# First stage of a perceiver block: context features on two array halves, grouped values, step factors on GpSimd

### Which function is being tuned?

```python
def _L0_xattn_ref(x, context, context_mask, Wq, Wk, Wv, Wo):   # 16 heads of 16
    q = (x @ Wq).reshape(B, N, HEADS, hd).transpose(0, 2, 1, 3)
    k = (context @ Wk).reshape(B, M, HEADS, hd).transpose(0, 2, 1, 3)
    v = (context @ Wv).reshape(B, M, HEADS, hd).transpose(0, 2, 1, 3)
    scores = einsum('bhid,bhjd->bhij', q, k) * hd ** -0.5
    scores = where(context_mask, scores, -finfo.max)
    return einsum('bhij,bhjd->bhid', softmax(scores), v) ... @ Wo
# fourth layer, s4d: the "step factors" are functions of dt, A and C alone
    dtA = dt[:, None] * A          # complex, 128 x 64 per half
    dC = C * (exp(dtA) - 1.0) / A
    powers = exp(dtA[:, :, None] * arange(L))
```

### Which lines change?

Keys and values: the last 64 features of the two halves of the context are put on the two halves of the partitions, so that two matmuls of 64 rows, each on its half of the array and each for a bank of its own, take the place of two padded ones; the fill of the fourth layer's keys is changed alike. Values are filled in groups of four banks (two at the end) instead of one bank after each score, with two scores ahead of each half of a group. Step factors are computed on GpSimd, except two reciprocals, which VectorE does after head 0's maximum. The queries of heads 0 to 3 are moved into qst straight from q_hi and q_lo, later ones by way of memory. Zeros in kst are set on chip and the mask scratch has 3 rows instead of 16. The order of the loads changes: weights of the keys and the context come first, the small inputs of the step factors last.

```diff
-        rows_scratch = nc.dram_tensor("rows_scratch", [16, M], F32).ap()
+        rows_scratch = nc.dram_tensor("rows_scratch", [3, M], F32).ap()
...
-        ctxT = sb("ctxT", [P, 2, M], F32, prep)
+        ctxT = sb("ctxT", [P, 3, M // 2], F32, prep)
...
+            def load_context(to, i, done):
+
+                cs = slice(i * 512, (i + 1) * 512)
+                halves = A["ctxT"].rearrange("f (h t) -> f h t", h=2)
+                sp.dma_start(to[:, 0:2, cs], halves[0:P, :, cs]).then_inc(S(done), 16)
+                for half in range(2):
+                    sp.dma_start(to[C1 * half:C1 * (half + 1), 2, cs], halves[P:CD, half, cs]).then_inc(S(done), 16)
...
             def load_masks(s):
                 for par in range(2):
-                    sp.dma_start(kst[64 * par + 48:64 * par + 64, s, :].bitcast(F32), rows_scratch).then_inc(S("kmask_in"), 16)
+                    sp.dma_start(kst[64 * par + 48:64 * par + 51, s, :].bitcast(F32), rows_scratch).then_inc(S("kmask_in"), 16)
...
-            for s in range(STACKS - 1):
+            sp.wait_ge(S("stacks_set"), 3)
+            for s in range(STACKS):
                 load_masks(s)
-            sp.wait_ge(S("q_lo_ready"), 2)
-            for n, q in enumerate((q_hi, q_lo)):
-                move(q_scratch[n], q[:, :, :], "q_out")
...
+                    frm = (q_hi, q_lo)[part][f, 0, :] if h < 4 else q_scratch[part, f, h // 8, :]
+                    move(qst[b + HD * r:b + HD * (r + 1), h % 4, :], frm, f"q_in{h % 4}")
...
+            sp.wait_ge(S("q_lo_ready"), 2)
+            for h in range(2):
+                load_queries(h)
             sp.wait_ge(S("kv_low"), CH)
             for par in range(2):
                 load_stack(0, par)
-            sp.wait_ge(S("q_out"), 32)
-            sp.wait_ge(S("stacks_set"), 2)
-            for h in range(4):
+            for h in range(2, 4):
                 load_queries(h)
+            for n, q in enumerate((q_hi, q_lo)):
+                move(q_scratch[n], q[:, :, :], "q_out")
             for par in range(2):
                 load_stack(1, par)
...
+            def fill_k(i, m):
...
+                for half in range(2):
+                    nc.tensor.matmul(banks[half], wk[:, 0, m * P:(m + 1) * P], ctxT[:, half, cs], start=True, stop=False)
+                for half, rows_ in enumerate(halves):
+                    nc.tensor.matmul(banks[half], wk[rows_, 1, m * P:(m + 1) * P], ctxT[rows_, 2, cs], start=False, stop=True)\
+                        .then_inc(S("fill"), 1)
...
+            def fill_v(g, first):
+
+                units = [(i, b) for i, (group, b) in enumerate(V_UNIT) if group == g]
                 for u in range(2):
+                    for h, s in first[2 * u:2 * u + 2]:
+                        pe.wait_ge(S("s_free"), 8 * h + s + 1)
+                        scores(h, s)
+                    for i, b in units:
...
+                        for half in range(2):
+                            nc.tensor.matmul(bank(b + half)[:, u * D:(u + 1) * D],
+                                             ctxT[:, half, (2 * i + u) * P:(2 * i + u + 1) * P], wv[:, 0, :],
+                                             start=True, stop=False)
+                    for i, b in units:
+                        for half, rows_ in enumerate(halves):
+                            last = nc.tensor.matmul(bank(b + half)[:, u * D:(u + 1) * D],
+                                                    ctxT[rows_, 2, (2 * i + u) * P:(2 * i + u + 1) * P], wv[rows_, 1, :],
+                                                    start=False, stop=True)
...
+            fill_v(0, ())
             for h in range(2):
                 pe.wait_ge(S(f"q_in{h}"), 64)
...
+            fill_v(1, first[0:4])
+            fill_v(2, first[4:8])
+            fill_v(3, first[8:10])
+            pe.wait_ge(S("m_ready"), 1)
+            pe.wait_ge(S("kv_high"), 2 * CH + 12)
+            max_row(0)
+            fill_v(4, first[10:12])
+            for h, s in first[12:]:
+                pe.wait_ge(S("s_free"), 8 * h + s + 1)
+                scores(h, s)
...
+            def keep_v(n):
...
+            for n in range(14):
+                keep_v(n)
                 if n == 7:
                     act.wait_ge(S("step_ready"), 1)
...
             send_max(0)
+            for n in range(14, 16):
+                keep_v(n)
...
+            nc.gpsimd.memset(kst[:, :, :].bitcast(F32), 0.0).then_inc(S("stacks_set"), 1)
...
+            pool.wait_ge(S("dt_ready"), 1)
+            link(pt(a[:, one], dtb[:, :], Ar, ALU.mult))
...
-            low_keys(0, 3)
...
+            low_keys(0, 6)
...
+            low_keys(6, 16)
...
                     split_row(0, 0)
+                    dve.wait_ge(S("divisors"), 1)
+                    for v in (sw[:, 1, :, :], sw[:, 0, 1, :]):
+                        nc.vector.reciprocal(v, v).then_inc(S("divided"), 1)
```

More of the change, by code:

```diff
@@ L125, in perceiver_kernel @@
         ostage = sb("ostage", [P, 2, T], F32, ph1)
+        early = ExitStack()
+        sb("below_early", [P, 9240], F32, early)
+        maskb = sb("maskb", [P, 3, 32], F32, early)
+        s4 = sb("s4", [P, 4, DH], F32, early)
+        dtb = sb("dtb", [P, DH], F32, early)
+        sw = sb("sw", [P, 5, 2, DH], F32, early)
+        early.close()
         prep = ExitStack()
-        ctxT = sb("ctxT", [P, 2, M], F32, prep)
+        ctxT = sb("ctxT", [P, 3, M // 2], F32, prep)
         q_hi = sb("q_hi", [P, 2, T], F32R, prep)
@@ L192, in perceiver_kernel @@
         over_ctx = ExitStack()
-        ctxT2 = sb("ctxT2", [P, 2, M], F32, over_ctx)
+        ctxT2 = sb("ctxT2", [P, 3, M // 2], F32, over_ctx)
         over_ctx.close()
@@ L249, in perceiver_kernel @@
         bank = lambda b: PS[:, b, :]
+        chunk = lambda c: slice((c // 2 + CH // 2 * (c % 2)) * 512, (c // 2 + CH // 2 * (c % 2) + 1) * 512)
         at = lambda *tags: {tag: n + 1 for n, tag in enumerate(tags)}
@@ L301, in perceiver_kernel @@
         AHEAD = 2
-        V_BANK = [4 + n % 4 for n in range(9)] + [(4, 5, 7)[n % 3] for n in range(1, 8)]
+        V_GROUP = [(4, 6), (4, 6), (4, 6), (4,), (4,)]
+        V_UNIT = [(g, b) for g, banks in enumerate(V_GROUP) for b in banks]
         def gu_of(n):
@@ L339, in move @@
                 sp.dma_start(to.bitcast(F32), rows_.bitcast(F32)).then_inc(S(done), 16)
-            sp.dma_start(x[:, :, :], A["x"].rearrange("(t p) d -> p t d", p=P)).then_inc(S("x_in"), 16)
[L342 to L359, removed]
@@ new lines, in load_context, with load_weight @@
+            def load_context(to, i, done):
[4 more added lines that the diff above has]
+                    sp.dma_start(to[C1 * half:C1 * (half + 1), 2, cs], halves[P:CD, half, cs]).then_inc(S(done), 16)
+            def load_weight(to, name, done):
+                sp.dma_start(to[:, 0, :], A[name][0:P, :]).then_inc(S(done), 16)
+                for half in range(2):
+                    sp.dma_start(to[C1 * half:C1 * (half + 1), 1, :], A[name][P:CD, :]).then_inc(S(done), 16)
@@ new lines, in _ @@
+            load_weight(wk, "L0_xattn_Wk", "wk_in")
+            load_context(ctxT, 0, "ctxT_in0")
+            sp.dma_start(x[:, :, :], A["x"].rearrange("(t p) d -> p t d", p=P)).then_inc(S("x_in"), 16)
+            load_context(ctxT, 1, "ctxT_in1")
+            sp.dma_start(ident[:, :], A["ident"]).then_inc(S("wq_in"), 16)
+            sp.dma_start(wq[:, :, :], A["L0_xattn_Wq"].rearrange("(k p) d -> p k d", p=P)).then_inc(S("wq_in"), 16)
+            sp.dma_start(mku[:, :], A["ctx_mask"].rearrange("(p j) -> p j", p=P)).then_inc(S("mku_in"), 16)
@@ new lines, in _ @@
+            load_context(ctxT, 2, "ctxT_in2")
+            load_context(ctxT, 3, "ctxT_in3")
+            load_weight(wv, "L0_xattn_Wv", "wv_in")
+            for half in range(2):
+                ns, ds = slice(NS * half, NS * (half + 1)), slice(DH * half, DH * (half + 1))
+                sp.dma_start(dtb[ns, :], A["L1_xattn_log_dt"][ds].partition_broadcast(NS)).then_inc(S("s4_in"), 16)
+                for n, name in enumerate(("A_reT", "A_imT", "C_reT", "C_imT")):
+                    sp.dma_start(s4[ns, n, :], A[name][:, ds]).then_inc(S("s4_in"), 16)
@@ L386, in load_queries @@
                 for r, part in enumerate((0, 1, 0)):
-                    move(qst[b + HD * r:b + HD * (r + 1), h % 4, :], q_scratch[part, f, h // 8, :], f"q_in{h % 4}")
-                sp.dma_start(qst[b + 48:b + 62, h % 4, :].bitcast(F32), rows_scratch[2:16, 0:T])\
-                    .then_inc(S(f"q_in{h % 4}"), 16)
+                    frm = (q_hi, q_lo)[part][f, 0, :] if h < 4 else q_scratch[part, f, h // 8, :]
+                    move(qst[b + HD * r:b + HD * (r + 1), h % 4, :], frm, f"q_in{h % 4}")
+                if h < 4:
+                    sp.dma_start(qst[b + 48:b + 49, h % 4, :].bitcast(F32), rows_scratch[2:3, 0:T])\
+                        .then_inc(S(f"q_in{h % 4}"), 16)
             def gather_head(h):
@@ L432, in load_weights @@
```

(168 more changed lines are left out.)

63 lines of the change are left out of this document (3 added, 60 removed).

### What did one profiled run look like?

How to read it: one execution, slowest core, us unless ns; L and a number is a source line. 1 busy time by engine, 2 the same in 40 slices (tenths; PEclk the granted TensorE clock), 3 DMA queues, 4 the chain that set the end, 5 groups by cost and what they waited for, 6 DMA issues and landing times.

```text
span 805.0 us, 10463 instructions
## 1 busy us (share of the span) xinstructions
PE 598.2 (74%) x3609; PEld 415.2 (52%) x3614; DVE 522.4 (65%) x1003; ACT 367.1 (46%) x627; POOL 227.8 (28%) x165
## 2 busy tenths in 40 slices
PE   3968899999998995694424695755904947479997
PEld 1447666666665662382312332323604636369997
DVE  1674378887777752389734479999588261356776
ACT  2412366666555664022212475665633203256664
POOL 3000000699800000250810000444040000059996
PEclk9989899999999998697655698887965989569999
DMA  7979106547465321703240000000000594000000
GB/s 191 153 86 139 18 12 77 66 57 89 58 79 67 94 77 41 256 15 99 82 139 18 1 0 0 1 1 0 1 0 0 195 421 193 0 2 1 2 1 15
DMA packets 33571, 55.25 MB, mean 69 GB/s; under 512 B 13128, under 2 KB 28232, under 8 KB 31312
## 3 DMA queue, kind: packets, MB, share of 16 engines
q1 hardware_dynamic: 33456, 54.56, 31.0%
q10 hardware_dynamic: 64, 0.03, 0.0%
HBM read 38.55 MB, written 1.31 MB: 50 GB/s over the span
## 4 chain that ended last, share of the span: by engine, by line
DVE 28%; PE 16%; issue 5%; ACT 4%; POOL 3%; DVEq 0%; ACTq 0%; POOLq 0%
DVE y L1574 5%; DVE EB L1616 4%; POOL prod L1228 3%; PE PS L808 3%; PE PS L819 2%; DVE euc L1738 2%; DVE h_part L1722 2%; DVE hw L1739 2%; ACT h_part L996 2%; PE PS L905 1%; DVE euc L1737 1%; PE PS L676 1%; DVE m L1578 1%; DVE zT L1580 1%; PE PS L865 1%
## 5 line engine op out<-in xcount | busy, mean ns | idle before, releaser
L1363 DVE TENSOR_REDUCE mxp<-PS 128x1 f32<-128x1024 f32 x128 | 151.2, 1219 | 45.8 <-PE PS L570 45.3
L987 ACT ACTIVATE prob<-PS 128x512 f32<-128x512 f32 x256 | 139.0, 595 | 78.2 <-PE PS L578 77.6
L578 PE MATMUL PS<-qst,kst 128*128 128x256 f32 x512 | 92.6, 301 | 10.9 <-DMA qst<-rows 8.0
L578 PEld LDWEIGHTS PS<-qst,kst 128*128 128x128 f32 x512 | 74.7, 189 | 47.6 <-ACT prob L987 30.8
L570 PE MATMUL PS<-kst,qst 128*128 128x512 f32 x256 | 76.8, 418 | 9.4 <-DVE k_lo L1306 7.2
L1245 POOL TENSOR_TENSOR AM<-AM,EB 128x4096 f32<-128x4096 f32 x4 | 35.4, 8854 | 126.2 <-ACT EB L1082 126.2
L595 PE MATMUL PS<-prob,vst 128*17 128x256 f32 x1024 | 68.1, 384 | 0.9 <-ACT prob L987 0.9
L905 PE MATMUL PS<-z_part,gu_part 128*128 128x256 f32 x432 | 63.0, 299 | 5.6 <-POOL gu_part L1255 5.6
L905 PEld LDWEIGHTS PS<-z_part,gu_part 128*128 128x128 f32 x432 | 57.3, 202 | 6.5 <-issue 6.0
L1574 DVE MAX8 y<-Asc 128x8 f32<-128x128 f32 x256 | 50.9, 276 | 8.4 <-ACT Asc L1057 8.4
L570 PEld LDWEIGHTS PS<-kst,qst 128*128 128x128 f32 x256 | 43.8, 192 | 21.0 <-issue 11.1
(11 more groups left out here) (334 smaller groups left out, 1091.1 us busy)
## 6 DMA issues: line engine op xcount, KB each, us to landing
kst<-k_hi SPq DMA_DIRECT2D x32, 256.0 KB, 6.6
gup<-in_gupT_dram SPq DMA_DIRECT2D x4, 2048.0 KB, 24.0
kst<-k_lo SPq DMA_DIRECT2D x16, 256.0 KB, 8.4
down<-in_downT_dram SPq DMA_DIRECT2D x4, 1024.0 KB, 26.0
ctxn<-in_ctx_dram SPq DMA_DIRECT2D x1, 3072.0 KB, 12.0
ctxT<-in_ctxT_dram SPq DMA_DIRECT2D x4, 512.0 KB, 5.7
opart<-ostage SPq DMA_DIRECT2D x128, 16.0 KB, 2.1
ctxT<-in_ctxT_dram SPq DMA_DIRECT2D x1, 2048.0 KB, 11.8
```

Of the source, the lines that this page charges most:

```text
L578: last = nc.tensor.matmul(bank(4 + j % 2)[:, u * T:(u + 1) * T], kst[:, h // 2 % STACKS, (2 * j + u) * P:(2 * j + u + 1) * P], qst[:, h % ...
L987: nc.scalar.activation(prob[:, i % BUFS, :], bank(4 + i % 2), ACT.Exp, scale=HD ** -0.5)\
L1363: nc.vector.reduce_max(mxp[:, n, s:s + 1], PS[:, 2 * (s % 2):2 * (s % 2) + 2, :].rearrange("p a b -> p (a b)"), AX).then_inc(S("s_free"), 1)
```

### What were the times without the change?

| what | value |
| --- | --- |
| time, median of 3 runs | 809.29 us (808.7 to 809.77) |
| the profiled execution's own time | 807.04 us |
| its span in the trace | 805.0 us |
| mean granted TensorE clock, share of full speed | 0.872 |
| busy: TensorE matmuls, VectorE, ScalarE, GpSimd | 598.2, 522.4, 367.1, 227.8 us |
| key stack piece of 256 KB, issue to landing (median over the span) | 8.4 us (low keys), 6.6 us (high keys) |

### What happened to the run time?

The kernel now needs 2.3% less time.

The changed kernel takes 790.88 us (median of 4 runs, 785.04 to 793.79) where the kernel before took 809.23 us (4 runs, 808.7 to 809.77). The ratio is 0.9772 with a 95% interval of 0.9745 to 0.98: faster, by about 18.4 us. The profiled execution is the quickest of the four (785.04 us, span 783.0 us against 805.0 us before), so differences between the two traces add up to 22.0 us and not to 18.4. The four runs of the new kernel also scatter over 9 us, and those of the old one here over 1 us; but seven runs of the old kernel, taken beside four of the experiments, scatter over 7 us (804.57 to 811.46).

The account below looks back on a forecast made before the run. Transfers and low keys, then TensorE's value matmuls and scores, were taken to bound the stretch before the loop. Its start was put at 70 us, saving some 26 us: 809.3 - 26 = 783 us, range 774 to 793.

Parts of the forecast that it names:

- What bounds the stretch: Ahead of the attention loop: until 52.4 us late queries, stack and low keys; then to 95.5 us TensorE's value matmuls and scores.
- first stack from 24 us, first score near 39 us: Before the loop: first key stack starts near 24 instead of 32 us, two queries ahead of it; first score near 39.
- The context should arrive a few microseconds earlier: First loads: the context comes a few microseconds earlier, since the small step-factor loads move behind it.
- The loop is unchanged: Attention loop: no saving counted there, since its next stack arrives in time.
- The second use of the split context hides behind VectorE: Second use of the split context: hidden behind VectorE, so it saves nothing.
- The strongest way to the other side: Serial half-array matmuls, 5 us group stalls and ScalarE waiting for GpSimd's angle reduction could return 28 us, leaving 811 us.

### Why was the prediction right, and where its sum went wrong?

The change is faster because TensorE works while it used to wait for the first key stack, and has less to do from there to the loop. 16.3 of the 22.0 us between the two traces are won by the loop's start, 95.5 to 79.2 us. With no values filled ahead of the first score the loop started at 87.8 us and the kernel took 798.9 us instead of 790.9: the largest single part of the gain (8.1 of 18.4 us), and one that both the start and the time show. With the step factors back on VectorE the start was 84.8 us and the time 797.1 us. With the last 64 features run as whole-array matmuls again, or with masks and queries moved as before, the start was 84.7 or 84.0 us, while the times (793.1 and 789.1 us) could not be told from 790.9. These parts overlap: 24.5 us taken one by one, 16.3 together, and with the step factors, the whole array and the old transfers all taken back at once the start was 91.0 us.

Point by point:

- The forecast was 783 us with a range of 774 to 793; 790.9 us lies inside, near the upper end. The saving was put at 26 us and measured at 18.4.
- What bounds the stretch was right: first transfers and low keys, then TensorE's value matmuls. With the transfers of before the first score waited 6.0 us for queries; with the step factors on VectorE the first value group waited 6.2 us for low keys.
- The step that failed is the term "first stack from 24 us, first score near 39 us". It measured 29.3 and 46.1 us. Two things had to end before the stack: the eighth low key, done at 27.8 us, and the transfers of two heads' queries, put ahead of it, which held the queue from 24.7 to 29.3 us. The queue ended last: in the kernel with a fourth query transfer per head put back the eighth low key was done at 26.4 us, and the stack still began at 29.1 us, right behind the queries. With the queries behind the stack, as before, it began at 26.8 us, as the eighth low key was done. From its first issue to the first score the stack then took 16.8 us, where 15 had been allowed. That is 7 of the 9 us by which the loop's start (70 forecast, 79.2 measured) was missed.
- The other 2 us: from first score to loop 31 us were forecast and 33.1 measured, 19.1 of them for values, 8.6 for scores, 0.6 for head 0's maximum row and 4.8 idle. The values lie within the 16 to 21 us forecast, but the row that these were read from does not give them: 32.8 us for 16 banks make 24.6 for 12 one after the other, or 18.5 with the half ones side by side. The scores had been put at 6 us. The reciprocals were counted at 2.7 us and took 2.56 by themselves. But TensorE then stood idle for 4.84 us, and for the next 4 us its granted clock was 0.50, the lower of its two levels: four score records took 2.35 us instead of 1.2. With the step factors on VectorE, and so with no reciprocals there, it stood idle for 2.2 and 0.4 us, the clock behind was 1.00, and the stretch was 29.1 us, 4.0 less.
- "The context should arrive a few microseconds earlier" held for its later pieces alone. The first key matmul runs at 9.4 us in both traces; two waits for the context, 3.0 us up to 17.5 us and 0.6 us up to 22.2 us, are gone. All six experiments keep the new order of the first loads, so what it is worth by itself was not tried.
- "The loop is unchanged" was wrong by 3.6 us in the good direction. TensorE's waits for the transfer of a head's maximum fell from 5.9 to 2.8 us, in the later heads. In the old loop's first 14 us the granted clock was 0.88, after the 2.1 us wait at its door; in the new one it was 1.00. One edit lies in the loop itself, and neither the forecast nor the list of changes has it: from the fifth head on, three transfers move a head's queries instead of four. With a fourth put back the loop took 216.7 us, but five other kernels with three took 215.4 to 217.1, so no effect of it is shown, and the cause of the 3.6 us stays open.
- "The second use of the split context hides behind VectorE" held. The stretch around it got 2.3 us shorter, but with the step factors on VectorE, and the second use split all the same, it did not; the cause is the meeting of VectorE and GpSimd told below.
- The strongest way to the other side, half-array matmuls one after the other, groups that stall and ScalarE waiting for GpSimd's angle reduction, did not occur. Half-array pairs ran at 1.7 times the speed, in the steady groups (46 to 66 us) TensorE had no recorded stall, and the angle reduction was done at 48.3 us, 7.2 us before ScalarE used it.

### What carries over to other kernels?

Look first for work that can be done in a wait whose end you can't move: four value banks ahead of the first score moved the loop's start by 8.6 us, more than any one change to what that score waits for (4.8 to 5.6 us). When several waits end within a few microseconds of each other, price each part of a change by what is then last, and expect less from all together than from their sum. A small operation put behind the one result that the next stage needs costs its own time and the slow return of the engine that it makes idle: 2.56 us of reciprocals cost TensorE 4.0 us here.

### What did the runs show of the hardware that was not expected?

TensorE's granted clock adds to what a short wait costs. The kernel with a fourth query transfer per head runs the same instructions as the changed one up to the loop. In its trace the low keys were done 1.4 us earlier and the first score came at the same 46.12 us, so TensorE waited 2.6 instead of 1.2 us. Busy time and clock of that kernel by stretch (PE, PEld, DVE, ACT, POOL, clock, DMA share, GB/s):

```profile
42.00:46.00 4.00, 1.51 (x11) 0.73 (x9) 0.00 (x0) 2.05 (x4) 3.62 (x5) 1.00 0.34 57
46.00:50.00 4.00, 3.88 (x10) 3.12 (x11) 2.35 (x2) 0.00 (x0) 0.79 (x2) 0.57 0.36 130
```

and of the changed kernel:

```profile
42.00:46.00 4.00, 2.91 (x16) 1.98 (x16) 0.00 (x0) 1.49 (x4) 3.58 (x6) 1.00 0.45 66
46.00:50.00 4.00, 3.88 (x21) 2.88 (x21) 2.36 (x2) 0.56 (x2) 2.02 (x4) 1.00 0.32 110
```

A mean of 0.57 lies close to the lower of the clock's two levels, 1.2 of 2.4 GHz: 10 records in those 4 us against 21, and the loop started 1.6 us later for keys that were ready earlier. The same happens in the fourth layer. There the turn from the first four heads to the next four took 24.4 us in the profiled execution of the changed kernel and 27.3 us in that of the kernel with whole-array matmuls put back, both with the same instructions in that place. The stretches of the latter,

```profile
538.20:542.20 4.00, 2.04 (x13) 1.04 (x11) 4.00 (x1) 1.05 (x2) 0.00 (x0) 1.00 0.00 0
542.20:546.20 4.00, 2.29 (x7) 2.29 (x8) 3.09 (x17) 1.07 (x2) 0.00 (x0) 0.60 0.00 0
546.20:550.20 4.00, 4.00 (x17) 3.88 (x17) 4.00 (x22) 0.59 (x1) 0.00 (x0) 0.54 0.01 2
```

have TensorE half idle and then some 7 us at a low clock, where the former had 0.98 to 1.00. So this turn moved the time by some 3 us for no reason in the change. In the four runs of the changed kernel the mean granted clock goes with the time (0.875 and 0.873 at 785.0 and 788.0 us, 0.866 and 0.862 at 793.7 and 793.8); that such turns make the whole 9 us scatter was not shown.

GpSimd and VectorE hold each other up by who begins first. Both multiply 128x2048 products at the same point of the second layer. Before:

```profile
353.82 4.55 POOL L1228 TENSOR_TENSOR prod<-qkv 128x2048 f32<-128x2048 f32 x1 [2.59 <-DVEq L1465]
354.13 6.39 DVE L1461 TENSOR_TENSOR prod<-qkv 128x2048 f32<-128x2048 f32 x1 [0.51 <-DVE sc L1456]
```

After:

```profile
333.11 2.29 DVE L1497 TENSOR_TENSOR prod<-qkv 128x2048 f32<-128x2048 f32 x1 [0.15 <-DVE sc L1492]
333.15 6.60 POOL L1322 TENSOR_TENSOR prod<-qkv 128x2048 f32<-128x2048 f32 x1 [2.59 <-DVEq L1501]
```

Where GpSimd began 0.3 us ahead, it took 4.6 us and VectorE's product 6.4 us; where VectorE began 0.04 us ahead, it took 2.3 us and GpSimd's product 6.6 us. The later one needs nearly what is left of the first and then its own time: 4.55 - 0.31 + 2.29 make 6.53 us (6.39 measured), 2.29 - 0.04 + 4.55 make 6.80 (6.60 measured). With the second order the stretch from the projection to the value products went from 41.1 to 38.8 us. All three traces with the step factors on VectorE (the kernel before and two of the experiments) have the first order, the five others the second; why VectorE starts 0.36 us later there was not tried. The Trainium skill (GPSIMD Engine Reference, Specifications) says that GpSimd's SBUF interfaces are shared with VectorE, with contention for VectorE instructions that have two SBUF inputs, and these traces agree (6.39 against 2.29 us for VectorE).

On GpSimd the form of TENSOR_SCALAR that does more was the cheaper one. Among the step factors, on 128x256 numbers, it took 0.85 us with one operation and one constant, and 0.40 us with two of each; on VectorE, before the change, both forms took 0.28 to 0.29 us. Why was not tried.
